# Routing weights of a mixture of experts: read back repeated from DRAM and multiplied by GpSimd, in place of a spreading matmul

## The edit

The 2048 x 64 routing weights are turned with eight transposes instead of sixteen (no high and low part), stored in a DRAM tensor `comb_rows` with one row per expert, and read back for each pair with each of two rows repeated over 64 partitions (two transfers of 512 KB into one of two buffers). The spreading matmul, its bank and the residual matmuls are gone; the gate and up products have two banks each. GpSimd multiplies the SiLU output by the repeated weights and VectorE then multiplies by up. The split of the weights moves from GpSimd to ScalarE (high) and VectorE (low), with three slots instead of two. The down product comes three blocks later instead of two. VectorE adds the residual at the end where it copied. The loops are written out.

```diff
-            k.link(nc.vector.tensor_copy(hi_lo[:, :, 0, :], sel[:, :, :]))
-            tt(hi_lo[:, :, 1, :], sel[:, :, :], hi_lo[:, :, 0, :].bitcast(F32), ALU.subtract).then_inc(comb_ready, 1)
...
-                        nc.gpsimd.tensor_copy(spread[:, slot, :, :], half_id[:, bass.ds((i * 2 + s) * 2, 2)].unsqueeze(2).broadcast_to([P, 2, MOE_F])).then_inc(w_ready, 1)
...
-                    if not shared:
-                        pe.wait_ge(hid_ready, base + n)
-                        nc.tensor.matmul(c_bank[:, :], spread[:, slot, :, :].rearrange("p a f -> p (a f)"),
-                                         combT[:, 512 * g:512 * g + 512], start=True, stop=True).then_inc(c_ready, 1)
...
-                def residual(g):
-                    for i in range(4):
-                        nc.tensor.matmul(y_bank[g][:, P * i:P * i + P], x[:, 4 * g + i, :], ident[:, :], start=False, stop=False)
...
-                        dve.wait_ge(c_ready, base + (n + 1 - NG))
-                        nc.vector.tensor_tensor(hid[:, n % 2, :], gu[:, n % 2, :], c_bank[:, :], ALU.mult).then_inc(hid_ready, 1)
...
-                    nc.vector.tensor_copy(x[:, 4 * g:4 * g + 4, :], (t_bank, g_bank, u_bank, c_bank)[g][:, :].rearrange("p (t d) -> p t d", t=4)).then_inc(x_ready, 1)
...
+            tt(sel[:, :, :], sel[:, :, :], inverse[:, :].unsqueeze(2).broadcast_to(wide), ALU.mult).then_inc(comb_ready, 1)
...
+        LAG, RING, SLOTS = 3, 4, 3
+        g_bank, u_bank = ([m.bank(f"{n}{i}") for i in range(2)] for n in ("g", "u"))
+        y_bank = [m.bank(f"y{i}") for i in range(NG)]
+        norm = Norm(nc, m, x, xnT, ident, eps, stats, banks=[g_bank[0], u_bank[0]])
+        logit_bank = comb_bank = [g_bank[1], u_bank[1]]
+        turn_bank = g_bank + u_bank
...
+        comb = m.sb("comb", [P, 2, TOKENS])
+        gate, scaled, hid = m.sb("gate", [P, 2, 512]), m.sb("scaled", [P, 2, 512]), m.sb("hid", [P, RING, 512])
...
+        @block.sync
+        def _(sp):
+            def load_weights(unit):
+                if unit >= 2:
+                    sp.wait_ge(w_ready, unit - 1)
+                source = io["pairs"][:, W * (unit - 1):W * unit] if unit else io["shared"]
+                sp.dma_start(raw[:, unit % 2, :], source).then_inc(raw_loaded[unit % 2], 16)
+            def load_comb(pair):
+                if pair >= 2:
+                    sp.wait_ge(scaled_ready, (pair - 1) * NG)
+                for a in range(2):
+                    row = comb_rows[2 * pair + a:2 * pair + a + 1, :, :].rearrange("e t p -> e (t p)")
+                    sp.dma_start(comb[MOE_F * a:MOE_F * a + MOE_F, pair % 2, :], row.broadcast_to([MOE_F, TOKENS])).then_inc(comb_loaded[pair % 2], 16)
+            load_weights(0)
+            load_weights(1)
+            sp.wait_ge(comb_kept, 2)
+            for odd in range(2):
+                sp.dma_start(comb_rows[:, odd:TILES:2, :], combT[MOE_E * odd:MOE_E * odd + MOE_E, :, :]).then_inc(rows_stored, 16)
+            sp.wait_ge(rows_stored, 32)
+            load_comb(0)
+            load_comb(1)
+            for unit in range(2, UNITS):
+                load_weights(unit)
+                if unit < PAIRS:
+                    load_comb(unit)
+            for g in range(NG):
+                sp.wait_ge(x_ready, g + 1)
+                sp.dma_start(out[:, 4 * g:4 * g + 4, :], x[:, 4 * g:4 * g + 4, :]).then_inc(stored, 16)
+            sp.wait_ge(stored, 16 * NG)
+        @block.gpsimd
+        def _(pool):
+            for n in range(NG, N):
+                pair, g = n // NG - 1, n % NG
+                if g == 0:
+                    pool.wait_ge(comb_loaded[pair % 2], 32 * (pair // 2 + 1))
+                pool.wait_ge(silu_ready, n + 1)
+                if n >= NG + 2:
+                    pool.wait_ge(hid_ready, n - 1)
+                nc.gpsimd.tensor_tensor(scaled[:, n % 2, :], gate[:, n % 2, :], comb[:, pair % 2, 512 * g:512 * g + 512], ALU.mult).then_inc(scaled_ready, 1)
+        @block.tensor
+        def _(pe):
+            def split_product(bank, w_slice, hi, lo, start, stop):
+                slot, cols = w_slice
+                nc.tensor.matmul(bank, w_hi[:, slot, cols], hi, start=start, stop=False)
+                nc.tensor.matmul(bank, w_hi[:, slot, cols], lo, start=False, stop=False)
+                return nc.tensor.matmul(bank, w_lo[:, slot, cols], hi, start=False, stop=stop)
+            def up(n):
+                unit, g = n // NG, n % NG
+                hi, lo = (t[:, 512 * g:512 * g + 512] for t in (tok_hi, tok_lo))
+                if g == 0:
+                    pe.wait_ge(w_ready, unit + 1)
+                if n >= 2:
+                    pe.wait_ge(silu_ready, n - 1)
+                split_product(g_bank[n % 2][:, :], (unit % SLOTS, slice(0, P)), hi, lo, True, True).then_inc(g_ready, 1)
+                if n >= 2:
+                    pe.wait_ge(hid_ready, n - 1)
+                split_product(u_bank[n % 2][:, :], (unit % SLOTS, slice(P, 2 * P)), hi, lo, True, True).then_inc(u_ready, 1)
+            def down(n):
+                unit, g = n // NG, n % NG
+                pe.wait_ge(lo_ready, n + 1)
+                split_product(y_bank[g][:, :], (unit % SLOTS, slice(2 * P, 3 * P)), hid_hi[:, n % RING, :], hid_lo[:, n % RING, :],
+                              unit == 0, unit == UNITS - 1).then_inc(hid_used, 1)
...
+            pe.wait_ge(tok_lo_ready, 1)
+            up(0)
+            pe.wait_ge(comb_ready, 1)
+            for i in range(TILES // 2):
+                last = nc.tensor.transpose(comb_bank[i // 4][:, P * (i % 4):P * (i % 4) + P], sel[:, 2 * i:2 * i + 2, :].rearrange("p s e -> p (s e)"), ident[:, :])
+                if i % 4 == 3:
+                    last.then_inc(comb_turned, 1)
+            pe.wait_ge(comb_kept, 2)
+            for n in range(1, N + LAG):
+                if n < N:
+                    up(n)
+                if n >= LAG:
+                    down(n - LAG)
+            for g in range(NG):
+                pe.wait_ge(y_kept, g + 1)
+                for i in range(4):
+                    t = 4 * g + i
+                    last = nc.tensor.transpose(turn_bank[g][:, P * i:P * i + P], yT[:, P * t:P * t + P], ident[:, :])
+                last.then_inc(turned, 1)
+        @block.scalar
+        def _(act):
+            def round_weights(unit):
+                act.wait_ge(raw_loaded[unit % 2], 16 * (unit // 2 + 1))
+                if unit >= SLOTS:
+                    act.wait_ge(hid_used, (unit - SLOTS + 1) * NG)
+                nc.scalar.activation(w_hi[:, unit % SLOTS, :], raw[:, unit % 2, :], ACT.Copy).then_inc(w_hi_ready, 1)
+            def silu(n):
+                act.wait_ge(g_ready, n + 1)
+                if n >= NG + 2:
+                    act.wait_ge(scaled_ready, n - 1 - NG)
+                elif n >= 2:
+                    act.wait_ge(hid_ready, n - 1)
+                nc.scalar.activation(gate[:, n % 2, :], g_bank[n % 2][:, :], ACT.Silu).then_inc(silu_ready, 1)
+            def high(n):
+                act.wait_ge(hid_ready, n + 1)
+                if n >= RING:
+                    act.wait_ge(hid_used, n - RING + 1)
+                nc.scalar.activation(hid_hi[:, n % RING, :], hid[:, n % RING, :], ACT.Copy).then_inc(hi_ready, 1)
+            norm.scalar_deviation(act)
+            for unit in range(2):
+                round_weights(unit)
+            for i in range(NG):
+                norm.scalar_keep_group(act, i)
+                act.wait_ge(norm.kept, i + 1)
+                nc.scalar.activation(tok_hi[:, 512 * i:512 * i + 512], xnT[:, 512 * i:512 * i + 512], ACT.Copy).then_inc(tok_hi_ready, 1)
+            for i in range(2):
+                act.wait_ge(logits_ready, 2 * i + 2)
+                last = nc.scalar.activation(score[:, 8 * i:8 * i + 8, :], logit_bank[i][:, :].rearrange("p (t e) -> p t e", e=MOE_E), ACT.Sigmoid)
+            last.then_inc(score_ready, 1)
+            silu(0)
+            for i in range(2):
+                act.wait_ge(comb_turned, i + 1)
+                nc.scalar.activation(combT[:, 4 * i:4 * i + 4, :], comb_bank[i][:, :].rearrange("p (c t) -> p c t", t=P), ACT.Copy).then_inc(comb_kept, 1)
+            for n in range(1, N + 1):
+                if n < N:
+                    silu(n)
+                high(n - 1)
+                if n % NG == 1 and 2 <= n // NG + 1 < UNITS:
+                    round_weights(n // NG + 1)
+            for g in range(NG):
+                act.wait_ge(hid_used, PAIRS * NG + g + 1)
+                nc.scalar.activation(yT[:, 512 * g:512 * g + 512], y_bank[g][:, :], ACT.Copy).then_inc(y_kept, 1)
+        @block.vector
+        def _(dve):
+            def weights_rest(unit):
+                dve.wait_ge(w_hi_ready, unit + 1)
+                nc.vector.tensor_tensor(w_lo[:, unit % SLOTS, :], raw[:, unit % 2, :], w_hi[:, unit % SLOTS, :].bitcast(F32), ALU.subtract).then_inc(w_ready, 1)
+            def hidden(n):
+                if n < NG:
```

(97 more changed lines are left out.)

199 lines of the change are left out of this document (removed).

## What the kernel has to compute

```python
tidx, tw = _gate(x, gate_w, gate_bias)
w_dense = jnp.zeros((T, E), tw.dtype).at[jnp.arange(T)[:, None], tidx].add(tw)

def body(acc, ws):
    wg, wu, wdn, cw = ws
    hmid = jax.nn.silu(x @ wg) * (x @ wu)
    return (acc + cw[:, None] * (hmid @ wdn), None)
y, _ = jax.lax.scan(body, jnp.zeros_like(x), (We_gate, We_up, We_down, w_dense.T))
y = y.reshape(b, s, h)
shared = jax.nn.silu(hidden_states @ Ws_gate) * (hidden_states @ Ws_up) @ Ws_down
return y + shared
...
x = x + _L1_ffn_ref(_layernorm(x, axis=-1), ...)
```

## Baseline

| | |
|---|---|
| median of 3 runs | 1096.8 us (1096.71 to 1099.24) |
| span of the profiled execution | 1095.1 us |
| TensorE matmul busy | 962.9 us (88%), 5400 instructions |
| VectorE busy | 872.4 us (80%) |
| ScalarE busy | 726.7 us (66%) |
| GpSimd busy | 119.4 us (11%), 140 instructions |
| DMA | 15.13 MB, mean 14 GB/s |

### Profiler output for the unedited kernel

The page is one execution under the profiler, slowest core; times in us unless marked ns, Lnnn a source line. Parts: engine busy times, 40 slices in busy tenths (PEclk is TensorE's granted clock), DMA queues, the critical chain, the costliest instruction groups (busy, mean ns, idle before and its releaser), DMA issues. The chain is left out here.

```text
span 1095.1 us, 18173 instructions
## 1 busy us (share of the span) xinstructions
PE 962.9 (88%) x5400; PEld 793.5 (72%) x5400; DVE 872.4 (80%) x1833; ACT 726.7 (66%) x2448; POOL 119.4 (11%) x140
## 2 busy tenths in 40 slices
PE   7799977578989898898987699963999999999997
PEld 5567765468979888897986377763777777777776
DVE  5378863569999999999996388867788888888887
ACT  4678837889898988989871688832444444444444
POOL 0000000100000200110120000000222222212220
PEclk9989988789999999999999899975999999999999
DMA  7000000000000000000000000000000000000001
GB/s 240 1 1 0 0 21 1 0 1 1 1 1 1 0 0 0 0 0 0 1 1 1 0 1 0 1 22 0 15 22 22 22 22 14 22 22 22 22 14 39
DMA packets 10650, 15.13 MB, mean 14 GB/s; under 512 B 2033, under 2 KB 8817, under 8 KB 10225
## 3 DMA queue, kind: packets, MB, share of 16 engines
q1 hardware_dynamic: 10320, 13.95, 4.3%
q10 hardware_dynamic: 288, 0.68, 0.2%
HBM read 13.58 MB, written 1.05 MB: 13 GB/s over the span
## 5 line engine op out<-in xcount | busy, mean ns | idle before, releaser
L838 ACT ACTIVATE f0t_prod<-f0t_ex 128x128 f32<-128x128 f32 x896 | 264.3, 387 | 0.9 <-DVE f0t_kept L973 0.7
L751 PE MATMUL f0t_weight<-f0t_diag,f0t_kept 128*128 128x128 f32 x1408 | 178.3, 290 | 40.9 <-DVE f0t_carrier L989 39.2
L751 PEld LDWEIGHTS f0t_weight<-f0t_diag,f0t_kept 128*128 128x128 f32 x1408 | 174.6, 205 | 44.3 <-issue 23.5
L1335 ACT ACTIVATE f1e_gate<-f1e_g 128x512 f32<-128x512 f32 x132 | 79.0, 599 | 171.7 <-PE f1e_g L1256 171.7
L1380 DVE TENSOR_TENSOR f1e_gu<-f1e_gate,f1e_u 128x512 f32<-128x512 f32 x132 | 90.7, 687 | 49.9 <-PE f1e_u L1256 28.9
L955 DVE SCALAR_TENSOR_TENSOR f0t_kept<-f0t_prod,f0t_bar 128x1024 f32<-128x1024 f32 x88 | 116.8, 1327 | 0.6
L1391 DVE TENSOR_TENSOR f1e_hid_lo<-f1e_hid,f1e_hid_hi 128x512 fp32r<-128x512 f32 x132 | 97.9, 741 | 0.1
L1387 DVE TENSOR_TENSOR f1e_hid<-f1e_gu,f1e_c 128x512 f32<-128x512 f32 x128 | 87.9, 687 | 8.4
L251 ACT ACTIVATE a1t_exps<-a1t_scores,a1t_neg_top 128x77 f32<-128x77 f32 x256 | 78.9, 368 | 19.9 <-DVE a1t_neg_top L277 19.6
L251 ACT ACTIVATE a0t_exps<-a0t_scores,a0t_neg_top 128x77 f32<-128x77 f32 x256 | 78.8, 365 | 19.1 <-DVE a0t_neg_top L277 19.1
L1342 ACT ACTIVATE f1e_hid_hi<-f1e_hid 128x512 fp32r<-128x512 f32 x132 | 82.4, 624 | 1.1 <-DVE f1e_hid L1387 1.1
(11 more groups left out here) (223 smaller groups left out, 2094.4 us busy)
## 6 DMA issues: line engine op xcount, KB each, us to landing
f1e_raw<-in_pairs SPq DMA_DIRECT2D x32, 192.0 KB, 2.4
main_x<-in_x SPq DMA_DIRECT2D x1, 1024.0 KB, 10.2
early_downT<-in_downT SPq DMA_DIRECT2D x1, 1024.0 KB, 8.2
early_up<-in_up SPq DMA_DIRECT2D x1, 1024.0 KB, 10.4
out_x<-main_x SPq DMA_DIRECT2D x4, 256.0 KB, 2.9
a0s_wk<-in_Wk SPq DMA_DIRECT2D x1, 512.0 KB, 4.5
a0s_wv<-in_Wv ACTq DMA_DIRECT2D x1, 512.0 KB, 5.6
a0s_wqT<-in_WqT SPq DMA_DIRECT2D x2, 256.0 KB, 7.1
```

Source lines behind the costliest of these rows:

```text
L751: last = nc.tensor.matmul(weight_bank[half][c // 4][:, P * (c % 4):P * (c % 4) + P], kept[:, half, s, P * c:P * c + P], diag[:, k % 2, s, ...
L838: last = nc.scalar.activation(prod[:, half, h, SUBKEYS * a:SUBKEYS * a + SUBKEYS], ex[:, k % 2, Y + SUBKEYS * h:Y + SUBKEYS * h + SUBKEYS] ...
L1335: nc.scalar.activation(gate[:, n % 2, :], g_bank[:, :], ACT.Silu).then_inc(silu_ready, 1)
```

## Expected

A loop over SyncE's queue was to bound the expert stage: 5.9 plus 4.7 us, about 10.6 per pair against 9.5. Over 30 pairs 33 us lost, less about 6 at the ends, gave 1124 us, range 1088 to 1155.

## Measured

The edit cost 5.2% of the run time.

The changed kernel took 1152.2 us (1151.6 to 1156.0) against 1096.9 us: the ratio is 1.052, interval 1.050 to 1.053. It is 55 us slower. I had forecast slower, by half as much.

What follows compares the result with a forecast made beforehand.

Steps and rivals of the forecast that it cites:

- a loop over SyncE's queue: Expert stage: weights wait behind 1 MB of rows, the rows for GpSimd, ScalarE for the weights; about 10.6 us per pair.
- 5.9 us from the multiply until the weights have landed: First part of the loop per pair: 2.4 us for a weight load alone plus about 3.5 us for 1 MB of rows.
- 3.5 us for 1 MB: Time the repeated rows add ahead of the weights in the queue, from 13.95 MB moved in 47 us.
- The other half of the loop: From landing on: rounding 0.5, SiLU 0.6, two GpSimd multiplies of 1.79 us each; 4.7 us, handovers not counted.
- my 10.6: Forecast period of the loop per expert pair in us, against 9.5 before; 33 us lost over 30 pairs.
- the 9.5 I counted: Time of an expert pair (four blocks) before the change, in us, from 42 blocks in 100 us.
- the 6 I took for them: Some 6 us saved outside the loop: before the stage cast, subtraction and half the transposes dropped, later the residual matmuls.
- TensorE would keep its pace at about 1062 us: Strongest way to the other side: weights there within 3.5 us of the last multiply; faster by over 0.3% had chance 0.18.
- the two engines might hinder each other: Expert stage: GpSimd works most of the time beside VectorE; if they hinder each other, the loop grows; no size given.
- 0.9 us per pair: Gain on TensorE in the expert stage: one matmul of ten and the loop branches removed, 8.6 us or a little less.

## Looking back

### Why the prediction was right in its direction and wrong in its size

**The main cause, a loop over SyncE's queue: right.** The kernel became 55 us slower because each pair of experts waits for its weights behind 1 MB of routing rows, 11.57 us per pair against 9.7. I said that SyncE's order closes a loop: the weight load stands behind 1 MB of repeated routing rows, these wait for GpSimd's last multiply of a unit, and ScalarE needs the weights before it can go on with the blocks that feed that multiply. The trace shows ScalarE waiting for the weights in each of 29 pairs, the loop turning in 10.95 to 12.64 us, 11.57 on average, and the expert stage 56 us longer where the kernel lost 55. With each weight load asked for one unit earlier, and nothing else changed, the kernel took 1108.2 us instead of 1152.2. With the rows no longer read back and SyncE's order kept it took 1112.7 us.

**The failed step: 5.9 us from the multiply until the weights have landed.** It took 7.7 us on average. I had added 3.5 us for 1 MB, from the mean rate of all loads of the kernel before (297 GB/s), to the 2.4 us of a weight load alone. Two things were missing. The rows go in two transfers to 64 partitions each, whose issues take SyncE 1.14 us before it comes to the weights; and such transfers ran at 215 GB/s. With one transfer of the same 1 MB over 128 partitions the weights were issued 0.38 us after the rows and landed 4.9 us later instead of 6.5, and the kernel took 1106 us; with 64 distinct rows per transfer in place of one row 64 times it stayed at 1151.9 us. The packets agree: one of 8 KB took 607 ns (median) in the changed kernel, 309 ns with the one transfer and 313 ns in the kernel before. So the split over two halves of the partitions, with its issues, is what I left out, and not the repetition.

The Trainium skill has this in "SBUF — State Buffer", section "Door 1: The DMA port swizzle (why `[64,N]` ≈ `[32,N]`)": partitions 0 to 63 reach 8 of the 16 ports, and 1 MiB to them moved at 196 GB/s against 328 over 128 partitions. The traces agree in kind, with 215 and 370, which are counted over the queue's own time.

**The other half of the loop, rounding, SiLU and two multiplies: 4.7 us, measured 3.8 on average and 3.6 in most pairs.** GpSimd's multiply took 1.29 us and not 1.79. I had scaled it from a subtraction of 384 columns with a median of 1.345 us, which mostly ran beside VectorE; its shortest, 0.99 us, would have given 1.3. That this half came out shorter was no merit of the forecast: it hid part of the error in the first. The two errors left some 11.5 us against my 10.6, and over 30 pairs the difference of the periods seen (11.57) and forecast (10.6) is 29 us, as much as the 28 us between 1152 and 1124. (The pair of before took 9.7 us and not the 9.5 I counted, and the ends gave back some 5 us less than the 6 I took for them; these two about cancel.)

**A second loop that I did not see.** I held that without the first loop TensorE would keep its pace at about 1062 us. It does not: with the weights loaded in time the pair still took 10.17 us, above the 9.7 us of before. VectorE now subtracts the weights' low part after it has made the hidden block 2 of a unit, when TensorE already stands at block 0 of the next one and waits 1.5 us per pair for it; GpSimd's multiply adds its own 1.29 us to the way there and stretches VectorE's subtraction for the low part of a hidden block (`hid_lo`) from 0.68 to 1.5 us. I had said that the two engines might hinder each other and so lengthen the first loop, without a price (and GpSimd was busy 47 of 100 us, not most of the time); of a second loop I had said nothing. Splitting the weights one block earlier, beside the earlier loads, brought 1057.2 us; leaving the split and giving the multiply to VectorE, beside the earlier loads, 1047.4 us. But while the first loop stood, giving GpSimd's multiply to VectorE gained nothing: 1159.6 us.

**What the change removes was real.** I counted 0.9 us per pair, a little more at best, for the spreading matmul and the loop branches. Once neither loop is in the way (earlier loads, and VectorE multiplies) the pair goes from 9.7 to 8.25 us. The ends gave back little: the stage's first routed block came 2 us sooner, and the stretch behind the last one was 0.8 us longer, where I had taken some 6 us less in all.

### What to carry to other kernels

When a load is moved behind a bulk transfer in one queue, follow what that transfer waits for: if an engine needs the load in order to produce the very thing that the transfer waits for, the queue's latency becomes the period, however idle the DMA engines look (they were busy about half the time here, 0.49 of the expert stage). Count the period as issue times plus transfer at the rate of that transfer's own partitions plus the engines' part, and ask for small loads one turn before large ones. When such a wait is removed, look for the next loop before counting on the bottleneck's full rate: here it was worth 1108 against 1057 us, the step from a kernel slower than before (1097 us) to a faster one.

### What was not expected of the hardware

- **Half the partitions, lower rate.** Two 512 KB transfers to 64 partitions each ran at 215 GB/s of the queue's own time (607 ns for a packet of 8 KB), the same 1 MB over 128 partitions at 370 (309 ns); the repetition of a DRAM row made no difference.
- **GpSimd beside VectorE.** With the weights loaded and split earlier, GpSimd multiplied two SBUF operands in 62 of 100 us, and VectorE's subtraction of two SBUF operands took 1.48 us (mean) instead of 0.68, while its multiply of one SBUF and one PSUM operand stayed at 0.68. The Trainium skill states it in "SBUF — State Buffer", section "Who interferes with whom": a VectorE instruction with two SBUF inputs contends with a GpSimd instruction that reads SBUF. The traces agree. They also show how: whichever starts second is held. In the kernel with earlier weight loads the two stretched subtractions, at 909.26 and 911.26 us, started while a multiply ran and ended 0.55 us after it did (910.74 against 910.19, 912.77 against 912.22); and a multiply that started at 906.86, just behind a subtraction, took 1.77 us instead of 1.29, while the subtraction kept its 0.69:

```profile
906.79 0.69 DVE L1335 TENSOR_TENSOR f1e_hid_lo<-f1e_hid,f1e_hid_hi 128x512 fp32r<-128x512 f32 x1
...
906.86 1.77 POOL L1202 TENSOR_TENSOR f1e_scaled<-f1e_gate,f1e_comb 128x512 f32<-128x512 f32 x1 [0.71 <-ACT f1e_gate L1283]
```

That moving the multiply from GpSimd to the fuller VectorE is faster (1047.4 against 1057.2 us, the split placed later even) was the surprise.
- **SyncE's issues.** Each of the 64-partition transfers took SyncE 0.44 to 0.60 us to issue, and the weight load behind them 0.58 us; a weight load alone had taken 0.33 us. Behind a single 128-partition transfer it took 0.43 us. Why is open.
- **TensorE's clock.** The granted clock was 1.00 in this stage before and 0.95 after (850 to 950 us). In the changed kernel TensorE pauses for some 2.9 us in a pair. In 11 of the 29 pairs a run of six to eight matmuls behind such a pause starts 0.43 us apart instead of 0.23, which is the lower of the two levels (1.2 GHz); in the other pairs none does, though some pauses are nearly as long (2.79 us at 898.93, for one). One such run begins here:

```profile
910.32 0.50 PE L1207 MATMUL f1e_g<-f1e_tok_hi,f1e_w_hi 128*128 128x512 f32 x1 [2.93 <-DVE f1e_w_lo L1319]
...
911.44 0.63 PE L1208 MATMUL f1e_u<-f1e_tok_lo,f1e_w_hi 128*128 128x512 f32 x1
911.87 0.63 PE L1209 MATMUL f1e_u<-f1e_tok_hi,f1e_w_lo 128*128 128x512 f32 x1
```

With pauses of 1.5 us (the kernel with earlier weight loads) it stayed at 1.00. The lower clock has a small part in the 55 us: in ten of the eleven pairs the stretch from rounding to the next issue took 4.0 to 4.5 us instead of 3.6, as the unit's last SiLU waited 0.46 to 0.77 us for TensorE's gate product, and in none of the other 19. These excesses add up to some 6 us (an estimate from these rows; no run separates it).
